# Dispatch weights: the second expert's one-hots move from VectorE to GpSimd

## Chip, cores and metric
One core of a Trainium2 chip runs the whole program. The metric is the device time of one execution in microseconds; of several executions the median is taken.

## The reference
Two Flamingo blocks over `x` (8 sequences of 256 tokens, 128 wide) with gated cross-attention and a gated feed-forward each. Only the last feed-forward, a mixture of experts with two experts per token, matters here. Its 2048 tokens lie in 8 groups of 256; there are 8 experts with 64 places each per group:

```python
raw = softmax(x @ router_w)                        # 8 numbers per token
idx1, gate1 = argmax and value of raw              # first expert
idx2, gate2 = the same of raw without the first    # second expert
p1, p2 = how many tokens of the group came before in that expert
gate1, gate2 = 0 where p1, p2 >= C                 # C = 64
combine  = gate1 * onehot(idx1) * onehot(p1) + gate2 * onehot(idx2) * onehot(p2)   # (token, expert, place)
dispatch = (combine != 0)
expert_inputs  = einsum('GSEC,GSM->EGCM', dispatch, x)
expert_outputs = (gelu(expert_inputs @ w0) * (expert_inputs @ w1)) @ wo
out = einsum('EGCM,GSEC->GSM', expert_outputs, combine)
```

## The kernel before
Every engine runs its own program; they meet in semaphores (`wait_ge`, `then_inc`). What precedes the experts (the two attentions, the first feed-forward) ends at about 463 us. From there the last block goes in three stages: the gating and the sending of the tokens to their experts (to 515 us), the experts (to 635 us), and the way back.

**The gating** (L1392 to L1424, VectorE) runs over all 16 tiles of 128 tokens at once, in narrow instructions. It ends with four columns per tile: `slot1`, `slot2` (expert times 64 plus place, -1 for a token that found none) and `gate1`, `gate2`.

**The sending** runs over the 8 groups, called batches here, each of two tiles (`QT` = 2). Buffers are doubled and taken by the batch's parity `p`.
- VectorE, `weights` (L1427): for each of the two tiles two tensor_scalars of 128x512 on a row of numbers 0 to 511 (`iota_slot`): equal to the token's slot, times its gate. That is the one-hot of the first expert in `comb[p]` and of the second in `comb2[p]`. From batch 2 on it waits until TensorE has read `comb` of the batch two before (`cB_filled`).
- VectorE, `dispatch` (L1436): the sum of both over 128x1024 into `comb[p]` (L1438), and the comparison with zero into `disp[p]` (L1439), which signals `comb_ready`.
- GpSimd, `take_tokens` (L728): copies the batch's normalised tokens to `xs[p]` (L732). From batch 2 on it waits until TensorE has used the buffer (`xT_filled`).
- TensorE, `dispatch` (L1925): four matmuls in f32 (two passes each) of `xs` with `disp` (L1931), signalled by `xT_filled`, then eight transposes of `comb` (L1939).
- ScalarE (L929 to L933): takes the three banks to `xT` and `combT`.

In the order written out, batches 0 and 1 stand apart and the others in a loop of pairs, on VectorE, GpSimd and TensorE. GpSimd's next work behind its copies is `take_slots` (L743), which waits for all experts. TensorE's experts wait for the last `xT_drained`, `cA_drained` and `cB_drained` of ScalarE.

Operations that the prediction also names: L1053, a tensor_scalar on two columns in an earlier stage on VectorE; on GpSimd L615 (a subtraction of 128x400), L585 (a memset of 128x2048), L703 (a tensor_scalar of 128x128 by a per-partition scalar), L698 (a tensor_tensor of 100x512), L718 (the iota of 512), L568 and L641 (casts), L572 (a tensor_scalar that adds a constant).

Of the kernel before, what the change touches and what calls it, by code (L numbers as in the profile page):

```python
# [42 lines left out]
def build(nc, x, ctx_tiles, ctx_cols, mask, mask_head, mask_tail, w_first, w_rest, packed, we, out):  # L43
    fp32, bf16 = mybir.dt.float32, mybir.dt.bfloat16
    i32, u8 = mybir.dt.int32, mybir.dt.uint8
    ALU, ACT, AX = mybir.AluOpType, mybir.ActivationFunctionType, mybir.AxisListType
    ds = bass.ds

    B, _, S, K = mask.shape
    D = ctx_cols.shape[1]  # L50
    QT = S // 128
# [35 lines left out]
    with stack:  # L87
        def sb(name, shape, dt=fp32):
            return stack.enter_context(nc.sbuf_tensor(name, shape, dt))

        def sem(name):
            return stack.enter_context(nc.semaphore(name))
# [17 lines left out]
        dve_slot, pool_slot = sb("dve_slot", [128, 1]), sb("pool_slot", [128, 1])  # L110
# [125 lines left out]
        comb2 = [tri.take([128, QT, E * CAP]) for p in range(2)]  # L236
# [6 lines left out]
        iota_slot = fin.take([128, E * CAP])  # L243
        comb = [fin.take([128, QT, E * CAP]) for p in range(2)]
# [12 lines left out]
        gmx, gate1, gate2, least1, least2, keep1, keep2, place1, place2, slot1, slot2 = (fin.take([128, NT]) for _ in range(11))  # L257
# [27 lines left out]
        maskA_loaded, maskB_loaded, cnt_read = sem("maskA_loaded"), sem("maskB_loaded"), sem("cnt_read")  # L285
        small_ready, consts2_ready = sem("small_ready"), sem("consts2_ready")
        weights_ready = sem("weights_ready")
        cnt_filled, bad_ready, bad_filled, flag_ready = sem("cnt_filled"), sem("bad_ready"), sem("bad_filled"), sem("flag_ready")
        maskrow_ready, maskrow_saved = sem("maskrow_ready"), sem("maskrow_saved")
        aug_loaded = [[sem(f"aug{c}_loaded{p}") for p in range(2)] for c in range(2)]  # L290
# [18 lines left out]
        xs_ready, comb_ready = sem("xs_ready"), sem("comb_ready")  # L309
# [250 lines left out]
        def _(pool):  # L560
# [167 lines left out]
            def take_tokens(b, p, again):  # L728

                if again:  # L730
                    pool.wait_ge(xT_filled, b - 1)
                nc.gpsimd.tensor_tensor(xs[p], xn_all[:, ds(QT * b, QT), :], zero_col.unsqueeze(2).to_broadcast([128, QT, D]),  # L732
                                        ALU.add).then_inc(xs_ready, 1)

            pool.wait_ge(xn3_saved, B)
            take_tokens(0, 0, False)
            take_tokens(1, 1, False)
            with pool.Fori(1, B // 2) as i:
                for p in range(2):
                    take_tokens(2 * i + p, p, True)  # L740


            def take_slots(g, p, again):  # L743
# [225 lines left out]
        def _(dve):  # L969
# [320 lines left out]
            with dve.If(general > 0):  # L1290
                slow = Tally(dve, dve_gen)
                for b in slow.loop(0, B, 2):
# [5 lines left out]
                    for q in range(QT):  # L1298
                        last = nc.vector.bn_aggr(mvB[:, q, :], statsB[:, q, :])
# [13 lines left out]
                    for t in range(KT):  # L1313
                        rows = 128 if t < KT - 1 else KR
                        last = nc.vector.tensor_tensor(ctxN[0][0:rows, t, :], PS[0:rows, 128 * t:128 * t + 128], bv_row[0:rows, :], ALU.add)
                    last.then_inc(g_v_ready, 1)
                with dve.Fori(0, B) as b:
                    for q in range(QT):
                        dve.wait_ge(g_mask_loaded, 32 * b + (16 * q + 16))
                        nc.vector.tensor_copy(maskQF, maskQ).then_inc(g_mask_ready, 1)  # L1320
                        with dve.Fori(0, H) as h:
                            u = 2 * H * b + h + H * q
# [59 lines left out]
            def link(ins):  # L1382
                late.link(ins)
# [31 lines left out]
            for onehot, pos, least, keep, place, slot in ((m1, pos1, least1, keep1, place1, slot1),  # L1415
# [7 lines left out]
                link(nc.vector.scalar_tensor_tensor(slot, place, float(E * CAP + 1), keep, ALU.add, ALU.mult))  # L1423
                link(nc.vector.tensor_scalar(slot, slot, -1.0, None, ALU.add))  # L1424


            def weights(b, p, again):  # L1427
                if again:
                    dve.wait_ge(cB_filled, b - 1)
                for q in range(QT):  # L1430
                    u = 2 * b + q
                    for dst, slot, gate in ((comb[p], slot1, gate1), (comb2[p], slot2, gate2)):
                        nc.vector.tensor_scalar(dst[:, q, :], iota_slot, slot[:, ds(u, 1)], gate[:, ds(u, 1)],
                                                ALU.is_equal, ALU.mult).then_inc(weights_ready, 1)

            def dispatch(b, p):  # L1436
                dve.wait_ge(weights_ready, 4 * b + 4)
                link(nc.vector.tensor_tensor(comb[p], comb[p], comb2[p], ALU.add))  # L1438
                nc.vector.tensor_scalar(disp[p], comb[p], 0.0, None, ALU.not_equal).then_inc(comb_ready, 1)  # L1439

            weights(0, 0, False)
            dispatch(0, 0)
            weights(1, 1, False)
            dispatch(1, 1)
            for i in late.loop(1, B // 2, 2):
                for p in range(2):
                    weights(2 * i + p, p, True)
                    dispatch(2 * i + p, p)
# [667 lines left out]
```

## Time and profile before

| | us |
|---|---|
| median of 3 runs | 664.73 (663.7 to 666.41) |
| profiled execution, its own time | 662.97 |
| its span, first to last instruction | 661.2 |
| TensorE busy | 561.0 (85%) |
| VectorE busy | 409.5 (62%) |
| ScalarE busy | 260.3 (39%) |
| GpSimd busy | 141.6 (21%) |

The span's mean granted TensorE clock is 0.932. The busy shares are means over stages with different limits; the stage of this change has rows of its own below. PE is TensorE, DVE VectorE, ACT ScalarE, POOL GpSimd, PEld TensorE's loading of weights. In a timeline row stand the start, the duration, the engine, the line, what is written and read with its shape, the count, and in brackets the idle time before it with what ended it.

### The profile page before, as it was taken

The page shows a single profiled execution, that of the slowest core. Times are in us where ns is not written, and L with a number is a line of the kernel's source. Part 1 is how long each engine was busy: PE and PEld are TensorE (multiplying, and loading weights), DVE is VectorE, ACT ScalarE, POOL GpSimd, SP SyncE. Part 2 cuts the span into 40 slices and gives each one's busy share as a digit, 9 for nine tenths or more (in the row PEclk, how much of TensorE's full clock was granted, in tenths as well). Part 3 has the DMA queues.
Part 4 walks back from the last instruction along what each step waited for, and adds up shares of the span by engine and source line. Part 5 has one row for each costly group of instructions (what it writes and reads, how often), then busy time and mean ns, then how long its engine had stood idle before and what let it go on. Part 6 is the DMA issues. An engine that isn't in the chain of part 4 may idle for free.

```text
span 661.2 us, 9362 instructions
## 1 busy us (share of the span) xinstructions
PE 561.0 (85%) x2940; PEld 277.6 (42%) x2970; DVE 409.5 (62%) x909; ACT 260.3 (39%) x389; POOL 141.6 (21%) x213
## 2 busy tenths in 40 slices
PE   7796859889976789999999999995077999999987
PEld 3564536556653223333333333333044444444456
DVE  3469687788887888777777787411789222222233
ACT  1441313433430036666657666781023322222211
POOL 1183344334442400010210102202112000000031
PEclk9898989999997569999999999996579999999999
DMA  8542224335610101111111111200000011222002
GB/s 324 224 138 71 71 49 150 125 113 156 192 38 24 48 4 49 48 34 34 32 48 47 32 32 32 101 37 1 0 0 0 0 68 68 75 97 96 0 1 63
DMA packets 31011, 45.03 MB, mean 68 GB/s; under 512 B 3064, under 2 KB 27264, under 8 KB 29824
## 3 DMA queue, kind: packets, MB, share of 16 engines
q1 hardware_dynamic: 30256, 40.76, 19.5%
q10 hardware_dynamic: 720, 3.83, 1.4%
q8 instruction: 19, 0.31, 0.2%
q14 instruction: 16, 0.13, 0.1%
HBM read 35.26 MB, written 9.12 MB: 67 GB/s over the span
## 4 chain that ended last, share of the span: by engine, by line
PE 41%; issue 25%; DVE 24%; ACT 3%; DMA 2%; POOL 2%; SPq 2%; DVEq 1%; POOLq 0%; ACTq 0%
PE PS L1848 8%; PE PS L1833 7%; PE PS L1688 6%; PE PS L1516 5%; DVE low L1223 3%; PE PS L2016 2%; DMA high<-mask_rows 2%; PE PS L1537 2%; DVE qscale L1053 2%; PE PS L1552 2%; DVE nmax L1011 2%; DVE high L1047 1%; PE PS L1858 1%; PE PS L1664 1%; DVE high L1056 1%
## 5 line engine op out<-in xcount | busy, mean ns | idle before, releaser
L1223 DVE TENSOR_REDUCE low<-PS 128x1 f32<-128x400 f32 x256 | 141.0, 570 | 29.6 <-PE PS L1688 26.0
L897 ACT ACTIVATE high<-PS 100x1024 f32<-100x1024 f32 x128 | 127.2, 1024 | 43.9 <-PE PS L1833 43.6
L1688 PE MATMUL PS<-high 125*128 125x400 bf16 x256 | 90.8, 365 | 19.6 <-DVE low L1223 18.0
L1848 PE MATMUL PS<-high 100*32 100x256 f32 x1024 | 81.0, 390 | 0.9 <-ACT low L887 0.6
L1458 DVE TENSOR_TENSOR high<-PS,high 128x512 f32<-128x512 f32 x40 | 27.7, 692 | 77.2 <-PE PS L1975 77.2
L1833 PE MATMUL PS<-high 128*128 128x512 bf16 x226 | 71.5, 387 | 2.5 <-issue 0.5
L1688 PEld LDWEIGHTS PS<-high 125*128 125x128 bf16 x256 | 25.9, 101 | 75.4 <-DVE low L1223 42.2
L1516 PE MATMUL PS<-low 128*128 128x512 f32 (+1 forms) x128 | 51.2, 546 | 3.4 <-ACT low L780 2.7
L1552 PE MATMUL PS<-low 128*128 128x256 f32 (+1 forms) x208 | 52.3, 398 | 0.0
L942 ACT ACTIVATE high<-PS 128x512 f32<-128x512 f32 x40 | 23.9, 597 | 69.3 <-PE PS L1971 69.3
L780 ACT ACTIVATE low<-PS,nmax 128x1601 f32<-128x1601 f32 x16 | 25.5, 1592 | 53.3 <-DVE nmax L1011 53.3
L771 ACT ACTIVATE low<-PS 128x512 f32<-128x512 f32 x48 | 27.3, 596 | 40.5 <-PE PS L1537 40.5
L1971 PE MATMUL PS<-high,low 128*128 (+1 forms) x80 | 41.6, 602 | 1.1 <-ACT high L933 1.1
L1848 PEld LDWEIGHTS PS<-high 100*32 100x32 f32 x1024 | 20.9, 108 | 48.7 <-issue 42.0
L1552 PEld LDWEIGHTS PS<-low 128*128 128x128 f32 (+1 forms) x208 | 39.2, 197 | 4.7
L1975 PE MATMUL PS<-high,low 128*128 (+1 forms) x80 | 40.8, 592 | 0.0
L1957 PE MATMUL PS<-high,low 128*128 128x512 f32 x80 | 40.8, 592 | 0.0
L1516 PEld LDWEIGHTS PS<-low 128*128 128x128 f32 x128 | 24.4, 201 | 33.0 <-issue 25.8
L746 POOL TENSOR_TENSOR high<-low,zero 128x512 f32<-128x512 f32 x8 | 8.2, 1038 | 134.9 <-ACT low L952 129.7
L1537 PE MATMUL PS<-ident,low 128*128 128x128 f32 (+1 forms) x208 | 32.1, 290 | 3.2 <-ACT low L771 0.9
L1011 DVE TENSOR_REDUCE nmax<-PS 128x1 f32<-128x1601 f32 (+1 forms) x16 | 29.1, 1817 | 7.3 <-PE PS L1516 4.8
L1931 PE MATMUL PS<-high 128*128 128x512 f32 x32 | 17.6, 675 | 16.9 <-DVE high L1439 16.9
(216 smaller groups left out, 745.6 us busy)
## 6 DMA issues: line engine op xcount, KB each, us to landing
low<-in_experts_dram SPq DMA_DIRECT2D x8, 1080.0 KB, 4.9
low<-in_ctx_tiles_dram SPq DMA_DIRECT2D x8, 832.0 KB, 5.2
low<-in_ctx_cols_dram SPq DMA_DIRECT2D x8, 800.5 KB, 4.4
high<-k_parts SPq DMA_DIRECT2D x32, 150.0 KB
high<-q_parts SPq DMA_DIRECT2D x32, 96.0 KB
high<-in_mask_head_dram ACTq DMA_DIRECT2D x1, 2400.0 KB, 12.3
k_parts<-high SPq DMA_DIRECT2D x8, 300.0 KB, 2.4
k_parts<-high SPq DMA_DIRECT2D x8, 200.0 KB, 2.6
```

The lines of the kernel that those rows point to most:

```text
L897: nc.scalar.activation(probs8[0:TP, h % 8, :], ST[h % 2][0:TP, :], ACT.Exp).then_inc(P_ready, 1)
L1011: nc.vector.tensor_reduce(nmax[:, ds(u, 1)], src, AX.X, ALU.max, negate=True).then_inc(max_done, 1)
L1223: nc.vector.tensor_reduce(nm[p][:, at:at + 1], ring.bank(k)[:, 0:TAIL], AX.X, ALU.max, negate=True).then_inc(ring_drained, 1)
L1516: last = nc.tensor.matmul(dst[:, lo:hi], projT[p][:, 128 * q:128 * q + 128], ctxT[p][:, lo:hi], start=True, stop=True)
L1537: last = nc.tensor.transpose(bank_[0:rows, 128 * n:128 * n + 128], prob[q][:, 128 * t:128 * t + rows], ident[:, :])
L1552: last = nc.tensor.matmul(O_ps[:, 0:S], ctxN[p][0:rows, t, :], probT[0:rows, t, :], start=t == 0, stop=t == KT - 1)
L1688: nc.tensor.matmul(claim(ring)[:, 0:TAIL], qaug[p][0:RN, pair, r, 128 * q:128 * q + 128], kaug[p][0:RN, pair, :], start=True, stop=True).t ...
L1833: last = nc.tensor.matmul(ST[h % 2][:, 2 * S * n:2 * S * n + 2 * S], kflat[p][:, key:key + LW], qaug[p][:, pair, :, :].rearrange("p r s -> ...
L1848: last = nc.tensor.matmul(PV[32 * j:32 * j + 32, :], vaug[p][:, t, h, :], probs8[0:TP, slot, at:at + S], start=t == 0, stop=t == 3)
L1957: nc.tensor.matmul(bank[4 + p], wexp[p][:, at:at + 128], hid[k], start=c == 0, stop=False).then_inc(hid_used, 1)
L1971: nc.tensor.matmul(bank[k], wexp[p][:, 128 * c:128 * c + 128], rhs, start=True, stop=True).then_inc(a_filled, 1)
L1975: nc.tensor.matmul(bank[2 + k], wexp[p][:, at:at + 128], rhs, start=True, stop=True).then_inc(b_filled, 1)
```

## The change
GpSimd gets a function `take_seconds`, which makes both tiles' one-hots of the second expert for a batch and signals `second_ready`. From batch 2 on it waits until the comparison of the batch two before is done (`comb_ready`), as the sum has then read `comb2`. GpSimd's loop over the copies is written out over the batches, with `take_seconds(b)` ahead of `take_tokens(b)`. VectorE signals by a memset of one column (`gates_done`) that slots and gates are there, makes the first expert's one-hots alone, and waits for `second_ready` ahead of the sum.

```diff
@@ -285,6 +285,7 @@
         maskA_loaded, maskB_loaded, cnt_read = sem("maskA_loaded"), sem("maskB_loaded"), sem("cnt_read")
         small_ready, consts2_ready = sem("small_ready"), sem("consts2_ready")
         weights_ready = sem("weights_ready")
+        gates_done, second_ready = sem("gates_done"), sem("second_ready")
         cnt_filled, bad_ready, bad_filled, flag_ready = sem("cnt_filled"), sem("bad_ready"), sem("bad_filled"), sem("flag_ready")
         maskrow_ready, maskrow_saved = sem("maskrow_ready"), sem("maskrow_saved")
         aug_loaded = [[sem(f"aug{c}_loaded{p}") for p in range(2)] for c in range(2)]
@@ -733,11 +734,23 @@
                                         ALU.add).then_inc(xs_ready, 1)
 
             pool.wait_ge(xn3_saved, B)
+            def take_seconds(b):
+                if b >= 2:
+                    pool.wait_ge(comb_ready, b - 1)
+                for q in range(QT):
+                    u = QT * b + q
+                    last = nc.gpsimd.tensor_scalar(comb2[b % 2][:, q, :], iota_slot, slot2[:, u:u + 1], gate2[:, u:u + 1],
+                                                   ALU.is_equal, ALU.mult)
+                last.then_inc(second_ready, 1)
+
             take_tokens(0, 0, False)
             take_tokens(1, 1, False)
-            with pool.Fori(1, B // 2) as i:
-                for p in range(2):
-                    take_tokens(2 * i + p, p, True)
+            pool.wait_ge(gates_done, 1)
+            take_seconds(0)
+            take_seconds(1)
+            for b in range(2, B):
+                take_seconds(b)
+                take_tokens(b, b % 2, True)
 
 
             def take_slots(g, p, again):
@@ -1423,18 +1436,19 @@
                 link(nc.vector.scalar_tensor_tensor(slot, place, float(E * CAP + 1), keep, ALU.add, ALU.mult))
                 link(nc.vector.tensor_scalar(slot, slot, -1.0, None, ALU.add))
 
+            nc.vector.memset(dve_slot[:, :], 0.0).then_inc(gates_done, 1)
 
             def weights(b, p, again):
                 if again:
                     dve.wait_ge(cB_filled, b - 1)
                 for q in range(QT):
                     u = 2 * b + q
-                    for dst, slot, gate in ((comb[p], slot1, gate1), (comb2[p], slot2, gate2)):
-                        nc.vector.tensor_scalar(dst[:, q, :], iota_slot, slot[:, ds(u, 1)], gate[:, ds(u, 1)],
-                                                ALU.is_equal, ALU.mult).then_inc(weights_ready, 1)
+                    nc.vector.tensor_scalar(comb[p][:, q, :], iota_slot, slot1[:, ds(u, 1)], gate1[:, ds(u, 1)],
+                                            ALU.is_equal, ALU.mult).then_inc(weights_ready, 1)
 
             def dispatch(b, p):
-                dve.wait_ge(weights_ready, 4 * b + 4)
+                dve.wait_ge(weights_ready, 2 * b + 2)
+                dve.wait_ge(second_ready, b + 1)
                 link(nc.vector.tensor_tensor(comb[p], comb[p], comb2[p], ALU.add))
                 nc.vector.tensor_scalar(disp[p], comb[p], 0.0, None, ALU.not_equal).then_inc(comb_ready, 1)
 
```

## Rows read from the trace of the kernel before

**Rows 1.** Windows of the sending stage: busy us (instructions) of each engine, granted clock, DMA.

```profile
...
core 0: us, PE busy (x) PEld busy (x) DVE busy (x) ACT busy (x) POOL busy (x), PEclk, DMA share, GB/s
...
481.10:486.30 5.20, 5.17 (x12) 3.00 (x13) 3.72 (x6) 0.99 (x2) 0.61 (x1) 0.51 0.00 0
...
499.10:503.20 4.10, 2.85 (x12) 1.61 (x12) 4.03 (x7) 1.58 (x3) 1.25 (x1) 1.00 0.00 0
...
```

**Rows 2.** Waits of that stage, us in total, times, longest.

```profile
...
PE PS L1931 <- DVE high L1439: 16.9, 7, 8.9
...
```

**Rows 3.** Timeline of VectorE in that stage.

```profile
...
477.17 0.55 DVE L1433 TENSOR_SCALAR high<-high 128x512 f32<-128x512 f32 x1
477.62 0.55 DVE L1433 TENSOR_SCALAR low<-high 128x512 f32<-128x512 f32 x1
...
480.99 0.54 DVE L1433 TENSOR_SCALAR high<-high 128x512 f32<-128x512 f32 x1
...
486.78 0.55 DVE L1433 TENSOR_SCALAR high<-high 128x512 f32<-128x512 f32 x1 [1.90 <-PE PS L1939]
...
488.73 1.52 DVE L1438 TENSOR_TENSOR high<-high,low 128x1024 f32<-128x1024 f32 x1
...
494.10 0.99 DVE L1439 TENSOR_SCALAR high<-high 128x1024 f32<-128x1024 f32 x1
495.00 0.53 DVE L1433 TENSOR_SCALAR high<-high 128x512 f32<-128x512 f32 x1
...
499.11 0.54 DVE L1433 TENSOR_SCALAR high<-high 128x512 f32<-128x512 f32 x1
...
509.27 1.23 DVE L1438 TENSOR_TENSOR high<-high,low 128x1024 f32<-128x1024 f32 x1
510.53 0.69 DVE L1439 TENSOR_SCALAR high<-high 128x1024 f32<-128x1024 f32 x1
...
```

**Rows 4.** Timeline of GpSimd in that stage.

```profile
...
485.11 0.61 POOL L732 TENSOR_TENSOR high<-low,zero 128x256 f32<-128x256 f32 x1 [18.89 <-PE PS L1931]
488.43 0.73 POOL L732 TENSOR_TENSOR high<-low,zero 128x256 f32<-128x256 f32 x1 [2.71 <-PE PS L1931]
493.29 1.24 POOL L732 TENSOR_TENSOR high<-low,zero 128x256 f32<-128x256 f32 x1 [4.12 <-PE PS L1931]
...
```

**Rows 5.** Timeline of TensorE in that stage.

```profile
...
481.12 3.78 PE L1931 MATMUL PS<-high 128*128 128x512 f32 x4 [8.94 <-DVE high L1439]
...
515.23 1.10 PE L1971 MATMUL PS<-high,low 128*128 128x512 f32 x2 [1.09 <-ACT high L933]
...
```

**Rows 6.** GpSimd's instructions by line and shape: busy us, mean ns, idle before.

```profile
...
L698 POOL TENSOR_TENSOR high<-high,zero 100x512 f32<-100x512 f32 x8 | 8.3, 1038 | 77.3 <-PE PS L1848 77.2
...
L641 POOL CAST high<-high 128x3200 bf16<-128x3200 uint8 x1 | 2.9, 2852 | 0.0
...
L703 POOL TENSOR_SCALAR low<-rest_sb,gates 128x128 f32<-128x128 f32 x1 | 0.6, 624 | 0.1
L718 POOL IOTA high<- 128x512 f32 x1 | 0.6, 562 | 2.8 <-DVE dve_slot L1370 2.8
...
L568 POOL CAST identb<-ident 128x128 bf16<-128x128 f32 x1 | 0.3, 289 | 0.0
L572 POOL TENSOR_SCALAR vareps<-meanvar 128x4 f32<-128x4 f32 x1 | 0.2, 246 | 5.6 <-DVE meanvar L977 5.6
...
```

**Rows 7.** Timeline of an earlier stage, VectorE's line, then GpSimd's.

```profile
...
49.14 2.53 DVE L1053 TENSOR_SCALAR qscale<-qscale 128x2 f32<-128x2 f32 x1
...
48.96 0.94 POOL L615 TENSOR_TENSOR high<-high 128x400 bf16<-128x400 f32 x1
49.84 1.80 POOL L585 MEMSET high<- 128x2048 f32 x1
...
```

**Rows 8.** Windows ahead of the stage, where TensorE's clock falls.

```profile
...
449.00:451.00 2.00, 1.34 (x14) 0.72 (x6) 0.00 (x0) 0.88 (x3) 0.00 (x0) 1.00 0.00 0
451.00:453.00 2.00, 1.23 (x7) 0.99 (x8) 0.55 (x2) 0.04 (x1) 0.00 (x0) 0.77 0.04 8
...
```

## The prediction

> **What bounds the kernel now.** I read the 40 slices of the page first: the change lies in the stage in which the tokens are sent to their experts, where TensorE is neither idle nor full. Then I read that stage in windows [rows 1]. In a settled batch (499.1 to 503.2 us) VectorE is busy 4.03 of 4.10 us, TensorE 2.85, ScalarE 1.58, GpSimd 1.25. The waits name the order: TensorE's first matmul of a batch (L1931) waits 16.9 us in all for VectorE's comparison (L1439) [rows 2]. So VectorE bounds the stage, and the end of its last batch passes to the end of the kernel: its last comparison ends at 511.22 us [rows 3], the experts start at 515.23 [rows 5], and behind them runs a chain that doesn't depend on VectorE's rate here. A microsecond lost or won before 511.22 is one at the end. The start is different: the first batch meets TensorE at the lower of its clocks, 0.51 granted (1.2 GHz), needs 5.2 us there [rows 1], and VectorE waits 1.9 us for it [rows 3].
>
> **What goes.** Per batch two of VectorE's four one-hots. They start 0.45 us apart [rows 3], so 0.91 us goes per batch. Undisturbed, a batch takes 3.82 us (477.17 to 480.99) [rows 3]; without them 2.9.
>
> **What comes on GpSimd.** Sixteen TENSOR_SCALARs of 128x512 f32 with two per-partition scalars and two operations, two per batch; the trace has none. Let P be the time of one. Low end: the iota of that width, which reads nothing, 0.56 us. The tensor_tensor of that width took 1.04. The nearest in kind is L703, a tensor_scalar with one per-partition scalar on a quarter of the width: 0.624 us. Read as a fixed cost with the casts' rate behind it ((2852-289)/3072 = 0.834 ns a column), it gives 0.624 + 384 x 0.000834 = 0.94. Read as a rate above the 0.246 us of a four-column tensor_scalar ((624-246)/124 = 3.05 ns a column), it gives 0.624 + 384 x 0.00305 = 1.79. High end: four times L703, 2.5 us. All from [rows 6]. L703 is the nearest row and doesn't tell which reading holds, so I take the middle of its two, P = 1.37 us, and keep 0.56 to 2.5 for the range.
>
> **Do they run beside VectorE?** If they did, the 0.91 us per batch would be won. The rows say that they do not. GpSimd's copy of a batch's tokens (L732) takes 0.61 us while VectorE is idle. At 493.29, with VectorE's sum under way, it takes 1.24 us, and the comparison behind it 0.99 instead of 0.69; at 488.43 it takes 0.73, and the sum that starts 0.3 us later 1.52 instead of the 1.23 of an undisturbed one (509.27) [rows 3, 4]. Each disturbed batch lasts 4.11 (495.00 to 499.11) instead of 3.82: a copy of 0.61 us costs VectorE 0.29. Elsewhere it is plainer still: VectorE's L1053, on two columns, starts at 49.14 and takes 2.53 us, until 51.67, while GpSimd runs L615 and directly behind it a memset until 51.64 [rows 7]. VectorE stood through both. What the change leaves on VectorE (one-hots, sum, comparison) is of the kinds that stood. So I let the two engines take turns, and charge VectorE each burst of GpSimd less 0.32 us (0.61 - 0.29): a pair of one-hots costs 2P - 0.32 = 2.42 us.
>
> The Trainium skill, SBUF — State Buffer, section "Who interferes with whom", puts it harder: whichever of the two gets the shared port pair first holds it for the whole instruction. Nothing would be taken off a burst then, 0.64 us more in each of seven bursts, some 4.5 us later than my sum (an estimate). The 0.29 for a copy of 0.61 [rows 3, 4] stands between that and sharing, so I keep 0.29.
>
> **The sum.** New waits: GpSimd waits once for VectorE's memset after the gates; with it wait all pairs, the copies of batches 2 to 7 and, far behind, the slots of the outputs, which wait for all experts anyway. VectorE waits for GpSimd's pair ahead of each sum; behind that stand the comparison and so TensorE. GpSimd's pair for batch b waits for the comparison of b-2, and its copy stands behind the pair; from batch 2 on it thus works a batch ahead. No DMA is issued on any of it. Writing GpSimd's loop out saves its branches, in time that it spent idle (2.71 and 4.12 us ahead of a copy [rows 4]); no row prices the longer program, and I put nothing for it.
> - Batch 0: start 477.2, 0.1 for the hand-over (my allowance), VectorE's own two one-hots 0.91, the pair of batch 0 2.42. The pair of batch 1 waits for nothing and follows directly, so as at L1053 the sum stands behind it too: 2.42. Then 1.23 + 0.69 + 0.05 of gaps. Ready at 485.0; before, TensorE took it at 481.12 [rows 5].
> - Batch 1: TensorE still finds its clock low. Before, from its first matmul (481.12) to VectorE's next free one-hot (486.78) 5.66 us passed [rows 3, 5]. VectorE with GpSimd's next burst needs 2.9 + 2.42 + 0.29 = 5.6 for its own batch. Both end at 490.7.
> - Batches 2 to 6: five times 2.9 + 2.42 + 0.29 = 5.61, so 518.7.
> - Batch 7: nothing is left for GpSimd, 2.9, so 521.6.
>
> That is 10.4 us after 511.22. In general the shift is 14P - 8.8 for P up to 1.4 and 16P - 11.6 above it (there VectorE's batch 1 outlasts TensorE's wait): -1.0 at 0.56, +4.4 at 0.94, +5.8 at 1.04, +17.0 at 1.79, +28.4 at 2.5. Break-even is P = 0.63.
>
> The profiled execution took 662.97 us, 661.2 of span and 1.8 around it; 10.4 more is 673.4. The median of the runs, 664.73, lies 1.76 above it, and that difference stays: **675.1 us**.
>
> TensorE's clock: its share of a batch falls from 2.85/4.1 to about 2.85/5.6. At 449 to 453 us, busy 1.34 and 1.23 of 2 us, the granted clock fell from 1.00 to 0.77 [rows 8], while in this stage it held at 1.00 [rows 1]. A fall in mid-stage costs nothing, as 5.2 us at the low clock fits into 5.6. If it lasts to the end of the stage, batch 6 and 7 on TensorE stand behind each other (up to +4.4: 2 x 5.2 + 0.9 instead of 2.9 + 4.0), and that is for the upper end.
>
> **Rivals.**
> 1. *Side by side.* The engines don't hinder each other in these instructions; the place is the sum and the comparison of batches 2 to 7. Then batch 0 is ready at 477.3 + 2.74 + 1.97 = 482.0, VectorE resumes at 487.7, and GpSimd sets the rate with 2P + 0.61 + 0.1 = 3.45: five of them and 2.9 end at 507.9, 3.4 early, 661.4 us; at P = 1.04 VectorE sets it with 2.9 and it is 657.9. It decides if the sum stays at 1.23 us with GpSimd busy. For it: GpSimd was busy only 1.25 us a batch [rows 1]. Against it: L1053 and the stretched sum [rows 3, 7].
> 2. *A cheap one-hot.* GpSimd's tensor_scalar streams as its casts do: 0.18 fixed (0.289 less 128 columns of 0.834 ns) and 512 x 0.834 ns are P = 0.61, a shift of -0.3, 664.5 us. Against it: L703 would then take what the 128-column cast takes, 0.289, and took 0.624 [rows 6]. The Trainium skill, GPSIMD Engine Reference, section "4.1 Engine selection", calls one-input work on this engine roughly line-rate, which speaks for this rival; the row of L703 doesn't agree.
> 3. *A dear one-hot.* The cost grows with the columns and with the second operation: P about 2.0 gives +20.4, 685.2; at 2.5 it is 693.1. For it: the two operations, of which L703 has one.
> 4. *The clock.* My forecast with the low clock at the end of the stage: up to 679.5.
>
> That the change does nothing at all can't be: the sixteen instructions leave one engine for the other.
>
> **How the numbers follow.** Forecast (P from about 0.9 to 1.8, in turns) 0.50, 668 to 683 us; clock 0.16; dear one-hot 0.13; cheap one-hot 0.11; side by side 0.08; anything else 0.02. A measurement of this kernel tells about 0.5% (3.3 us) from no change. Slower by more: the first three, 0.79. Within: the cheap one-hot and half of the rest, 0.12. Faster: side by side and the other half, 0.09. The range, 666 to 690, leaves out side by side and the lower half of the cheap one-hot below, and P above about 2.3 above, a fifth in all.
>
> **What would show it.** GpSimd's row of the new tensor_scalar gives P; undisturbed ones are those of batch 0 and 1, less VectorE's turns. The sums and comparisons of batches 0 to 6 get longer, those of batch 7 stay at 1.23 and 0.69. VectorE's one-hots start some 5.6 us apart from batch to batch. The first comparison ends near 485, the last near 522, and the experts start 4 us after it with nothing changed behind. The prediction is wrong if the batches come 2.9 to 3.5 us apart, if P is under 0.7 us, or if the first comparison ends before 483.

## The result and the profile after

The changed kernel takes 679.92 us (median of 4 runs, 676.28 to 680.41) against 664.92 before, 15.0 us more. The ratio over all its runs, two more of 675.61 and 680.0 among them, is 1.0206, with a 95% interval of 1.0165 to 1.0248: it is slower by 2.1%. The forecast was 675.1, in a range of 666 to 690.

The profiled execution took 676.28 us, its span 674.6 against 661.2. The difference lies in the stage of the change: from VectorE's first one-hot to the first expert, 477.17 to 515.23 us before (38.1 us), 476.08 to 527.11 now (51.0). In the changed kernel L742 is GpSimd's one-hot, L733 its copy of the tokens, L1446, L1452 and L1453 are VectorE's one-hots, sum and comparison, L1945 and L1953 TensorE's matmuls and transposes, L1985 the experts. VectorE in the first two batches, in a settled one and at the end, as a timeline (start, duration, in brackets the idle time before it and what ended it):

```profile
...
481.05 1.72 DVE L1452 TENSOR_TENSOR high<-high,low 128x1024 f32<-128x1024 f32 x1 [3.96 <-POOL low L742]
...
485.59 1.23 DVE L1452 TENSOR_TENSOR high<-high,low 128x1024 f32<-128x1024 f32 x1 [0.68 <-POOL low L742]
...
502.81 1.63 DVE L1452 TENSOR_TENSOR high<-high,low 128x1024 f32<-128x1024 f32 x1 [1.97 <-POOL low L742]
504.47 1.15 DVE L1453 TENSOR_SCALAR high<-high 128x1024 f32<-128x1024 f32 x1
505.54 1.28 DVE L1446 TENSOR_SCALAR high<-high 128x512 f32<-128x512 f32 x2
...
522.41 0.69 DVE L1453 TENSOR_SCALAR high<-high 128x1024 f32<-128x1024 f32 x1
...
```

GpSimd's timeline: one-hots of the first batches, and the same settled batch.

```profile
...
478.87 2.07 POOL L742 TENSOR_SCALAR low<-high 128x512 f32<-128x512 f32 x1
480.93 2.07 POOL L742 TENSOR_SCALAR low<-high 128x512 f32<-128x512 f32 x1
...
485.47 3.12 POOL L742 TENSOR_SCALAR low<-high 128x512 f32<-128x512 f32 x1
...
502.75 0.61 POOL L733 TENSOR_TENSOR high<-low,zero 128x256 f32<-128x256 f32 x1
503.34 3.20 POOL L742 TENSOR_SCALAR low<-high 128x512 f32<-128x512 f32 x1
506.53 2.23 POOL L742 TENSOR_SCALAR low<-high 128x512 f32<-128x512 f32 x1
508.73 0.61 POOL L733 TENSOR_TENSOR high<-low,zero 128x256 f32<-128x256 f32 x1
...
```

From 490.70 to 508.70 us GpSimd is never idle: 3.20 + 2.23 for the pair and 0.61 for the copy, less small overlaps, are the 5.98 us from copy to copy (502.75 to 508.73). VectorE, the bound before [rows 1], now sits idle for 1.97 us of each batch, until GpSimd's pair is there. The waits of the stage (us in total, times, longest) say the same:

```profile
...
PE PS L1945 <- DVE high L1453: 26.3, 7, 12.5
...
DVE high L1452 <- POOL low L742: 15.6, 8, 4.0
...
```

TensorE's wait for VectorE has grown from 16.9 [rows 2] to 26.3 us, and behind it stands a new one of 15.6, of VectorE for GpSimd. Last, the windows, where before each settled batch had a granted clock of 1.00 [rows 1]:

```profile
...
490.70:496.70 6.00, 2.95 (x5) 1.37 (x5) 3.98 (x4) 0.88 (x2) 6.00 (x4) 0.72 0.00 0
496.70:502.70 6.00, 4.22 (x22) 2.45 (x20) 3.97 (x4) 2.46 (x5) 6.00 (x4) 1.00 0.00 0
502.70:508.70 6.00, 2.95 (x7) 1.41 (x8) 3.97 (x4) 0.85 (x3) 6.00 (x4) 0.85 0.00 0
...
```

The columns are TensorE, its weight loads, VectorE, ScalarE, GpSimd, the granted clock. GpSimd is busy 6.00 of 6.00. TensorE's clock falls between two batches and comes back.

### The profile page after: what moved, and what is told of

Same layout as the page of the kernel before. It is cut to its first block, busy times and chain, and to the rows that moved or that the text cites. A ratio compares the mean times of both kernels' runs of the same rounds, so it can differ in the third digit from the quotient of the medians.

```text
span 674.6 us, 9373 instructions
## 1 busy us (share of the span) xinstructions
PE 566.6 (84%) x2970; PEld 279.9 (41%) x2970; DVE 408.8 (61%) x894; ACT 260.4 (39%) x389; POOL 180.5 (27%) x229
## 4 chain that ended last, share of the span: by engine, by line
PE 43%; issue 23%; DVE 21%; POOL 9%; ACT 2%; DVEq 0%; DMA 0%; SPq 0%; ACTq 0%; POOLq 0%
PE PS L1862 9%; PE PS L1847 8%; PE PS L1702 7%; POOL low L742 6%; PE PS L1530 5%; DVE low L1236 3%; PE PS L2030 2%; DVE qscale L1066 2%; PE PS L1551 2%; PE PS L1566 2%; DVE nmax L1024 2%; DVE high L1060 1%; PE PS L1872 1%; PE PS L1678 1%; DVE high L1069 1%
## 5 line engine op out<-in xcount | busy, mean ns | idle before, releaser
L1847 PE MATMUL PS<-high 128*128 128x512 bf16 x256 | 78.2, 387 | 0.5 <-DMA high<-low 0.3
L742 POOL TENSOR_SCALAR low<-high 128x512 f32<-128x512 f32 x16 | 41.6, 2609 | 11.1 <-DVE dve_slot L1439 11.1
L1945 PE MATMUL PS<-high 128*128 128x512 f32 x32 | 20.8, 785 | 26.3 <-DVE high L1453 26.3
L1985 PE MATMUL PS<-high,low 128*128 (+1 forms) x80 | 41.7, 602 | 1.1 <-ACT high L946 1.1
```

The source lines that it names most:

```text
L742: last = nc.gpsimd.tensor_scalar(comb2[b % 2][:, q, :], iota_slot, slot2[:, u:u + 1], gate2[:, u:u + 1], ALU.is_equal, ALU.mult)
L1847: last = nc.tensor.matmul(ST[h % 2][:, 2 * S * n:2 * S * n + 2 * S], kflat[p][:, key:key + LW], qaug[p][:, pair, :, :].rearrange("p r s -> ...
L1985: nc.tensor.matmul(bank[k], wexp[p][:, 128 * c:128 * c + 128], rhs, start=True, stop=True).then_inc(a_filled, 1)
```

## Experiments

A time without a ratio is that of one execution.

### The changed kernel twice more

> The changed kernel once more, to see a second profile of it: its runs lie at 676 and at 680 us. Pace theory (GpSimd sets the rate, each batch its pair of one-hots and its copy): batches 5.98 us apart again, VectorE waits about 2 us per batch for GpSimd. Turns theory (my prediction's: VectorE stands through each burst of GpSimd): no such wait would stay, the sums and comparisons would carry the whole pair. If the 4 us between the runs are TensorE's clock, a profile at 680 shows the low clock at the last batch or at the start of the experts, with more than 4.0 us from the last comparison to the experts; one at 676 shows 4.0.

> The changed kernel a third time, for a profile at 680 us. As before: batches 5.98 apart. If the clock makes the difference between 676 and 680, a profile near 680 shows TensorE at 1.2 GHz in the last batch or in the experts' first microseconds, and one near 676 shows it at 2.4 there.

677.49 and 678.15 us. Pace theory and turns theory are the two named in the expectation. Both executions show batches 5.98 us apart and VectorE's wait of 1.97, so the pace theory holds and the turns don't. The timelines of TensorE at the end of the stage, first in the profile of 676.28, then in that of 678.15:

```profile
...
517.72 3.39 PE L1945 MATMUL PS<-high 128*128 128x512 f32 x4 [3.20 <-DVE high L1453]
...
523.16 1.98 PE L1945 MATMUL PS<-high 128*128 128x512 f32 x4 [1.19 <-DVE high L1453]
...
527.11 1.10 PE L1985 MATMUL PS<-high,low 128*128 128x512 f32 x2 [1.09 <-ACT high L946]
...
```

```profile
...
517.76 1.98 PE L1945 MATMUL PS<-high 128*128 128x512 f32 x4 [1.56 <-DVE high L1453]
...
523.21 3.55 PE L1945 MATMUL PS<-high 128*128 128x512 f32 x4 [2.60 <-DVE high L1453]
...
528.72 1.10 PE L1985 MATMUL PS<-high,low 128*128 128x512 f32 x2 [1.09 <-ACT high L946]
...
```

The same four matmul records on 512 columns take 1.98 us at 2.4 GHz and 3.39 to 3.78 where the clock is at 1.2 GHz for most of them. In the one execution batch 6 has the low clock, which costs nothing; in the other batch 7, and the experts start 5.51 instead of 3.95 us after its first matmul. That is 1.6 of the 1.9 us between the two. The execution of 677.49 differs otherwise: its stage begins 1.26 us later (477.34 instead of 476.08). What the runs at 680 us have beyond that no profile caught; it stays open.

### One of the two one-hots on GpSimd

```diff
-                for q in range(QT):
-                    u = QT * b + q
-                    last = nc.gpsimd.tensor_scalar(comb2[b % 2][:, q, :], ...)
+                u = QT * b + 1
+                nc.gpsimd.tensor_scalar(comb2[b % 2][:, 1, :], ...).then_inc(second_ready, 1)
...
+                    if q == 0:
+                        nc.vector.tensor_scalar(comb2[p][:, q, :], ...)
```

> GpSimd makes the second expert's one-hot of tile 1 alone, VectorE the other three. Pace theory: GpSimd needs 2.1 to 2.7 + 0.6 = 2.7 to 3.3 us a batch and drops behind VectorE, which needs 3 x 0.457 + 1.23 + 0.69 + 0.1 and up to 1.1 of stretching, 3.4 to 4.5; batches 3.6 to 4.5 apart, no wait for GpSimd to speak of, time 661 to 668. Turns theory: 2.9 + 0.46 + (2.07 to 2.7 - 0.32) + 0.29 = 5.4 to 6.0 apart, time 674 to 678.

664.46 us, ratio to the kernel before 1.0009 (0.9992 to 1.0026). Batches 4.03 us apart (494.95 to 498.98), no wait for GpSimd but for the first batch. VectorE's timeline:

```profile
...
494.95 0.54 DVE L1444 TENSOR_SCALAR high<-high 128x512 f32<-128x512 f32 x1
495.40 0.54 DVE L1447 TENSOR_SCALAR low<-high 128x512 f32<-128x512 f32 x1
495.86 0.83 DVE L1444 TENSOR_SCALAR high<-high 128x512 f32<-128x512 f32 x1
496.81 1.22 DVE L1453 TENSOR_TENSOR high<-high,low 128x1024 f32<-128x1024 f32 x1
498.07 0.99 DVE L1454 TENSOR_SCALAR high<-high 128x1024 f32<-128x1024 f32 x1
498.98 0.54 DVE L1444 TENSOR_SCALAR high<-high 128x512 f32<-128x512 f32 x1
...
```

Turns would have given 5.4 us and more. So they are refuted, and GpSimd with its load halved isn't the bound. But there is no win either: of the 0.46 us that VectorE saves, GpSimd's one-hot takes 0.29 back (0.83 instead of 0.54), and the comparison still pays the copy's 0.30.

### What a one-hot costs on GpSimd

```diff
-    last = nc.gpsimd.tensor_scalar(..., slot2[:, u:u + 1], gate2[:, u:u + 1], ALU.is_equal, ALU.mult)
+    last = nc.gpsimd.tensor_scalar(..., slot2[:, u:u + 1], None, ALU.is_equal)
```

> GpSimd's one-hots without their multiplication: the second expert's gate is left out of the weights (comparison alone, one per-partition scalar). Undisturbed the two-operation one took 2.07 us. If L703's 0.624 us on 128 columns grows with the columns (0.246 + 512 x 3.05 ns), one operation takes 1.8 and the pace theory gives batches about 5.4 apart; if the second operation costs nothing, 2.07 and 5.98; if L703 is a fixed cost with the casts' rate behind it, 0.94, GpSimd is no longer the bound and the batches come 3.5 to 4 apart. Turns theory: the same change of each one-hot, one for one, in VectorE's batch.

```diff
-    last = nc.gpsimd.tensor_scalar(comb2[b % 2][:, q, :], iota_slot, ...)
+    for c in (0, 256):
+        last = nc.gpsimd.tensor_scalar(comb2[b % 2][:, q, c:c + 256], iota_slot[:, c:c + 256], ...)
```

> Each of GpSimd's one-hots cut into two of 256 columns, four instructions a batch instead of two. If the time grows with the columns above a fixed 0.25 us, one takes 1.16 undisturbed and the batch lengthens by about 0.5, to 6.5 us; if a large part is fixed (0.5 us and more), by 1 us and more, to 7 us. Pace theory: the batch grows by what GpSimd's four take beyond its two, VectorE's own instructions unchanged. Turns theory: VectorE's instructions can slip between four shorter ones, but the sum of all stays, so the batch grows by the same fixed costs and VectorE shows no wait.

The new line's instructions, with the shortest, median and longest duration in ns, first of the kernel with one operation, then of that with 256 columns:

```profile
...
L742 POOL TENSOR_SCALAR low<-high x16: 1556/1780/2334, 475.4 to 505.7; 128x512 f32<-128x512 f32 x16
...
```

```profile
...
L743 POOL TENSOR_SCALAR low<-high x32: 1212/1216/2312, 478.0 to 526.1; 128x256 f32<-128x256 f32 x32
...
```

Undisturbed, 2.07 us for 512 columns and two operations, 1.56 with one, 1.21 for 256 columns and two. So a column costs (2.07 - 1.21)/256 = 3.35 ns, the fixed part is 1.21 - 256 x 0.00335 = 0.35 us, and the second operation takes 0.51 of the 2.07. The cost grows with the columns. The two readings of L703 gave 0.94 and 1.79 for one operation on 512 columns; the measured 1.56 lies nearer the second, the one by a rate, and the second operation comes on top. With 256 columns the batches come 6.64 us apart (494.17 to 500.81 to 507.45), 683.1 us. With one operation they come 4.22 apart, and neither engine waits: 664.02 us, beside 663.83 for the kernel before. A GpSimd that keeps up wins nothing either, since VectorE's instructions are longer by more than the 0.91 it saves: the sum 1.50 instead of 1.23, the comparison 1.06 instead of 0.69, two one-hots 1.57 instead of 1.00, 1.21 in all.

### Without the copies

```diff
-                take_tokens(b, b % 2, True)
...
-                    last = nc.tensor.matmul(bank[p], xs[p][:, q, :], disp[p][:, q, :], ...)
+                    last = nc.tensor.matmul(bank[p], xn_all[:, QT * b + q, :], disp[p][:, q, :], ...)
```

> The changed kernel without GpSimd's copies of the tokens: TensorE reads the normalised tokens where they lie, its loop written out. Pace theory: the batch loses the copy's 0.6 us, 5.98 to 5.4, some 4 us in all; the sum, which began together with the copy and took 1.63 us, is back at 1.23. Turns theory: VectorE wins 0.29 a batch, 1.7 us in all.

673.61 us; batches 5.46 apart (496.10 to 501.56), the sums 1.23 to 1.28 from batch 1 on. As the pace theory has it: what leaves GpSimd leaves the batch, 0.52 of 0.6.

### Why a pair takes 5.41 us and not 4.14

```diff
-                nc.vector.tensor_scalar(disp[p], comb[p], 0.0, None, ALU.not_equal).then_inc(comb_ready, 1)
...
+                nc.scalar.activation(disp[b % 2], comb[b % 2], ACT.Sign).then_inc(comb_ready, 1)
```

ScalarE's loop is written out for it, with the sign of a batch ahead of the draining of the batch before. In this kernel and those below VectorE's loop is a plain `Fori`.

> The changed kernel with the comparison (nonzero weight) made by ScalarE as a sign, instead of by VectorE. GpSimd's pair takes 5.4 us a batch against 2 x 2.07 undisturbed. If VectorE's tensor_scalars (two one-hots 0.91 us, comparison 0.69) hold GpSimd up for about their own time, the pair shortens by 0.5 to 0.7 and batches come 5.3 to 5.5 apart; if GpSimd's one-hots slow down for another reason, they stay 5.98 apart. Turns theory: 0.69 to 1.15 less as well, and no wait of VectorE for GpSimd.

677.12 us, batches 5.96 us apart (502.55 to 508.51). My expectation of 5.3 to 5.5 missed: taking the comparison away from VectorE gave GpSimd nothing. In GpSimd's timeline the first one-hot of a pair starts at 509.04 and takes 3.33 us, and it starts beside the sum:

```profile
...
508.51 1.63 DVE L1459 TENSOR_TENSOR high<-high,low 128x1024 f32<-128x1024 f32 x1 [3.12 <-POOL low L743]
...
```

```profile
...
509.04 3.33 POOL L743 TENSOR_SCALAR low<-high 128x512 f32<-128x512 f32 x1
...
```

The sum ends at 510.14, 1.10 us after the one-hot's start. So the next kernel takes the sum away:

```diff
-                link(nc.vector.tensor_tensor(comb[p], comb[p], comb2[p], ALU.add))
```

> The changed kernel without VectorE's sum: the comparison reads the first expert's one-hots alone, so the second expert is left out of weights and dispatch; VectorE still waits for GpSimd's pair. Holding theory (new: each VectorE instruction here keeps GpSimd from its reading for its whole length, while a one-hot of GpSimd keeps VectorE only for the part in which it reads or writes): the first one-hot of a pair takes 3.2 us because it starts together with the sum and stands 1.1 us behind it; without the sum it takes 2.1 to 2.6, the pair 4.2 to 4.8, the batches come 4.8 to 5.4 apart. Its rival, that VectorE's tensor_scalars (one-hots and comparison) stretch the pair: 5.4 for the pair and 5.98 for the batch stay.

671.5 us, batches 5.42 apart (496.97 to 502.39), the pair 4.85. VectorE's comparison, then GpSimd's first and second one-hot:

```profile
...
496.97 1.10 DVE L1452 TENSOR_SCALAR high<-high 128x1024 f32<-128x1024 f32 x1 [3.12 <-POOL low L742]
...
```

```profile
...
497.51 2.80 POOL L742 TENSOR_SCALAR low<-high 128x512 f32<-128x512 f32 x1
...
500.29 2.07 POOL L742 TENSOR_SCALAR low<-high 128x512 f32<-128x512 f32 x1
...
```

The batch lost 0.56. Batch, pair and first one-hot lie just above what I expected (5.4, 4.8 and 2.6), because the comparison (496.97 to 498.07) now stands where the sum stood: the one-hot starts 0.56 us before its end. In five kernels the first one-hot is longer than an undisturbed one by about the time from its start to the end of VectorE's instruction beside it: 3.20 - 2.07 = 1.13 for 1.10 (503.34 to 504.44, changed kernel), 2.31 - 1.21 = 1.10 for 1.10 (256 columns), 1.26 for 1.10 (sign), 0.73 for 0.56 (no sum), 1.19 for 1.33 (no copies: 496.05 beside the sum of 496.10 to 497.38). The difference of up to 0.17 either way isn't explained. VectorE's own one-hots lengthen GpSimd's too, by less than their time: with one of two on GpSimd, its one-hot of 495.13 takes 2.60, 0.53 longer, beside two that end at 495.94.

The holding theory stands in this form: a sum or comparison of VectorE that is under way when a GpSimd one-hot starts keeps it waiting until it ends; a one-hot of 2 us and more makes an instruction of VectorE 0.3 to 0.5 us longer. Where both start nearly together, the runs show either: in the changed kernel the one-hots of 480.93 and 485.47 each start 0.12 us ahead of a sum; the first takes 2.07 and its sum 1.72, the second takes 3.12 and its sum 1.23. What decides between them stays open.

### The comparison moved instead

The same sign on ScalarE, in the kernel before, with all one-hots on VectorE (the diff is that of the sign above; ScalarE makes the sign of a batch ahead of the draining of the batch before it), then also without copies:

> The kernel before, with VectorE's comparison moved to ScalarE (one sign of 128x1024, made one batch ahead of ScalarE's own draining of the banks), all one-hots on VectorE. If an engine that isn't hindered by VectorE and has the time takes the work over, VectorE's batch falls from 4.1 to about 1.83 + 1.23 + 0.07 + 0.29 = 3.4 us, 4 us faster in all, 661. The rival: ScalarE's sign (about 1.1 us) is later than the comparison by 0.4 us and holds up its draining, so that TensorE waits as long as before: no difference.

> The same, and without GpSimd's copies (TensorE reads the normalised tokens where they lie): nothing of GpSimd is left beside VectorE. VectorE's batch falls to about 3.1 us, TensorE's own need is 2.85: 6 us faster than the kernel before, 659. Rival: as for the kernel with signs alone, if ScalarE sets the pace; then both are equal.

663.7 us, ratio 0.9989 (0.9975 to 1.0003), and 663.06, ratio 0.9978 (0.996 to 0.9995). Both fall far short of the 4 and 6 us I had hoped for, and the rival's reason is only a part of it: the sign takes 1.06 us, 0.37 more than the comparison, but ScalarE stands idle for 0.59 and 1.84 us by turns until VectorE's sum is there (second kernel, 495 to 508 us), so it doesn't set the pace. VectorE in the second of them:

```profile
...
497.74 0.55 DVE L1435 TENSOR_SCALAR high<-high 128x512 f32<-128x512 f32 x1
...
502.09 0.55 DVE L1435 TENSOR_SCALAR high<-high 128x512 f32<-128x512 f32 x1 [1.16 <-PE PS L1940]
...
505.21 0.55 DVE L1435 TENSOR_SCALAR high<-high 128x512 f32<-128x512 f32 x1
...
```

A batch takes 3.1 us, but every second one waits 1.16 for L1940, TensorE's transposes of the weights: with two buffers, VectorE comes back to the first only when they are through, and they stand behind sign and matmuls. They need neither. So they go first; ScalarE drains in the same new order, and VectorE also waits for the sign of the batch two before:

```diff
+                pe.wait_ge(sum_ready, b + 1)
...   the transposes of comb, first
+                pe.wait_ge(comb_ready, b + 1)
...   the matmuls with disp, behind them
```

> Signs on ScalarE, no copies, all one-hots on VectorE, and TensorE's transposes of a batch ahead of its matmuls, as they need the sum alone and not the sign. In the kernel with signs and no copies VectorE made two batches in 7.45 us: 6.2 of its own work and a wait of 1.17 for the transposes of the batch two before. If that wait was the rest of the bound, it goes, VectorE needs 3.1 us a batch, TensorE 2.9, and the stage ends some 5 us earlier: about 657 against 664. Rival: ScalarE (2.7 to 2.9 us a batch, one order for signs and drains) becomes the next late one, and half of it stays.

657.07 us, ratio 0.9879 (0.9847 to 0.9911): faster than both kernels, 1.2% under the one before, as expected. A settled batch as a window (columns as above):

```profile
...
485.20:488.30 3.10, 3.10 (x18) 2.09 (x17) 3.07 (x6) 2.53 (x5) 0.00 (x0) 1.00 0.00 0
...
```

VectorE and TensorE are both busy to the last tenth, ScalarE 2.53 of 3.10, GpSimd not at all.

## Why the prediction came out as it did

The direction, the place and the range held; two steps of the sum failed, in opposite directions.

1. **The price of a one-hot.** P was put at 1.37 us, the middle of two readings of L703. It is 2.07 undisturbed: one operation takes 1.56, nearer to the reading by a rate (1.79) than to the fixed cost (0.94), and the second operation, which I priced only in the rival of the dear one-hot (P about 2.0), adds 0.51. The bounds, 0.56 and 2.5, held.
2. **The turns.** I charged VectorE each pair less 0.32 us, from a copy of 0.61 us that cost it 0.29 [rows 3, 4] and from L1053 standing through a subtraction and a memset [rows 7]. Those rows hold, but a one-hot isn't such an instruction: in the batch above, the comparison (504.47 to 505.62) and a first one-hot of VectorE ran while GpSimd's one-hot of 503.34 to 506.53 was under way. VectorE's comparison and one-hots grew by 0.46 and 0.28 us, not by the 3.8 of a pair (2 x 2.07 - 0.32). With the right P in my own formula, 16 x 2.07 - 11.6 = 21.5, the forecast would have been 686.2. The low P and the harsh charge cancelled each other in good part: that 675.1 lies within 5 us of 679.9 is luck.
3. **What took the turns' place.** I had GpSimd work a batch ahead from batch 2 on, so that VectorE never waited for a pair; it waits 1.97 us for each. What sets the pace is GpSimd's own rate, which I had only as the rival *side by side*, with a chance of 0.08 and, at too low a P, the wrong sign: 2P + 0.61 + 0.1 is 4.85 at 2.07. It comes to 5.98 mainly because VectorE's sum holds the first one-hot up by 1.1 us, the reverse of the charge that I made.

Step by step, in us from VectorE's first one-hot:

| | forecast | measured |
|---|---|---|
| batch 0 ready for TensorE | 7.8 | 7.5 (483.55) |
| VectorE at batch 2 | 13.5 | 12.1 (488.15) |
| batches 2 to 6, each | 5.61 | 5.87 (488.15 to 517.50) |
| batch 7 | 2.9 | 5.6 (517.50 to 523.10) |
| last comparison | 44.4 | 47.0 |

Before, the last line was 34.05 [rows 3]. In the first line the pair is dearer (2.61 + 2.07), but the sum did not stand behind the next pair: it ran at 481.05 in 1.72 us. Batch 7 is the plainest miss of the turns: with nothing left for GpSimd beside it, VectorE was to need 2.9 us. It waited for the pair of batch 7 as for all others, and the copy of batch 7, which I had counted with batch 6, ran beside its sum (1.63).

The clock went as I had it, with a smaller price: it falls in the middle of the stage at no cost, and where it met batch 7 it cost 1.6 us, of the 4.4 that I allowed.

The Trainium skill, SBUF — State Buffer, section "Who interferes with whom", gives the shared ports to whoever issues first for the whole instruction, with the other fully blocked. For a one-hot that meets a sum under way the trace agrees: it takes 1.13 us longer, for 1.10 to the sum's end. For VectorE behind a one-hot the measurement differs, and decides: one of 3.20 us cost the comparison 0.46 us, and one of 2.07 cost the first sum 0.49. The Trainium skill, GPSIMD Engine Reference, section "4.1 Engine selection", calls one-input work roughly line-rate. Here a column of this tensor_scalar takes 3.35 ns against 0.834 for a cast [rows 6], so this form does not run at that rate.

## What to carry to other kernels

Before work is moved to an engine that looks idle, price it in its own form there: the number of operations and columns, not the nearest instruction of the same width, and ask whether that engine then finishes a round within the old round (here 2 x 2.07 + 0.61 = 4.75 against 4.11 us; it can't). Work moved off VectorE to GpSimd came back here as longer instructions on both; the comparison on ScalarE, which had 2.5 us a batch free, left VectorE's sum at 1.23 us. And where a moved piece wins nothing, look for the wait that has become the next one: here two buffers and an order on TensorE that made transposes wait for a result that they don't read.

## What the runs showed of the hardware that I had not expected

GpSimd's tensor_scalar with two per-partition scalars and two operations (f32) costs 0.35 us and 3.35 ns a column; with one operation 1.56 us on 512 columns. A VectorE sum of two tiles in SBUF that was under way held a GpSimd one-hot up for as long as it still ran, 1.10 us of its 1.63, while the one-hot, longer than either, held VectorE up by less than 0.5. And TensorE, busy some 3 of 6 us, lost its high clock in about every second batch, so that the same matmuls took 1.98 us in one batch and up to 3.78 in another.
